# Attention values as fp32 products in column groups, and the fp16 part of the expert weights on ScalarE, in a decoder block

**Profile.** The page is one execution under the profiler, slowest core; times in us unless marked ns, Lnnn a source line. Parts: engine busy times, 40 slices in busy tenths (PEclk is TensorE's granted clock), DMA queues, the critical chain, the costliest instruction groups (busy, mean ns, idle before and its releaser), DMA issues. The chain is left out here.

```text
span 1723.0 us, 32776 instructions
## 1 busy us (share of the span) xinstructions
PE 1213.8 (70%) x9312; PEld 724.2 (42%) x9321; DVE 1057.6 (61%) x2640; ACT 609.9 (35%) x1074; POOL 962.9 (56%) x671
## 2 busy tenths in 40 slices
PE   0957675558675477745763204999999999999998
PEld 0435443335333254323542202555555555555554
DVE  3379666987777887679957614444444444445443
ACT  2126144054431361431614202433433344434443
POOL 1179435782436853357914463565665665666664
PEclk9975688656896657977566556999999999999999
DMA  7455315551245530256410266887887887877776
GB/s 240 136 187 178 104 38 153 183 183 56 54 75 188 185 131 25 46 133 213 158 38 0 58 123 185 179 201 193 191 212 187 189 211 191 195 160 145 131 142 93
DMA packets 158839, 245.11 MB, mean 142 GB/s; under 512 B 22176, under 2 KB 99040, under 8 KB 158736
## 3 DMA queue, kind: packets, MB, share of 16 engines
q1 hardware_dynamic: 113328, 151.78, 29.4%
q0 software_dynamic: 41104, 84.24, 24.7%
q10 hardware_dynamic: 4352, 8.45, 1.5%
HBM read 142.21 MB, written 90.24 MB: 135 GB/s over the span
## 5 line engine op out<-in xcount | busy, mean ns | idle before, releaser
L1189 POOL DMA_INDIRECT out<-y,idx_s x160 | 254.2, 1589 | 202.6 <-issue 80.4
L1449 PE MATMUL ps<-wbuf,hT 128*128 (+1 forms) x800 | 216.2, 382 | 0.0
L1426 PE MATMUL ps<-wbuf,xT 128*128 x640 | 210.3, 329 | 0.2 <-issue 0.2
L1427 PE MATMUL ps<-wbuf,xT 128*128 x640 | 210.1, 328 | 0.0
L1428 PE MATMUL ps<-wbuf,xT 128*128 x640 | 210.0, 328 | 0.0
L1341 DVE SCALAR_TENSOR_TENSOR h<-th,ps 128x192 f32<-128x192 f32 x160 | 56.5, 353 | 226.6 <-ACT th L1205 226.6
L750 DVE TENSOR_TENSOR p_lo<-p,p_hi 128x1280 f16<-128x1280 f32 x64 | 180.5, 2823 | 23.9 <-ACT p_hi L501 14.8
L1175 POOL DMA_INDIRECT xg<-x_rows,idx_g x160 | 156.9, 981 | 65.7 <-issue 31.7
L1205 ACT ACTIVATE th<-ps 128x192 f32<-128x192 f32 x160 | 52.8, 330 | 310.1 <-PE ps L1428 310.1
L386 POOL DMA_INDIRECT table<-pay,pos x128 | 125.0, 977 | 41.3 <-issue 41.3
L403 POOL TENSOR_TENSOR wst<-fw,wscb 128x1536 f16<-128x1536 f32 x28 | 82.9, 2962 | 86.7 <-DMA split_w<-wst 47.5
(11 more groups left out here) (256 smaller groups left out, 2959.0 us busy)
## 6 DMA issues: line engine op xcount, KB each, us to landing
wbuf<-split_w SPq DMA_DIRECT2D x224, 160.0 KB
split_w<-wst SPq DMA_DIRECT2D x28, 768.0 KB, 5.6
split_w<-wst SPq DMA_DIRECT2D x28, 512.0 KB, 3.8
fw<-w SPq DMA_DIRECT2D x28, 384.0 KB, 3.4
fw<-v SPq DMA_DIRECT2D x28, 384.0 KB, 4.4
act<-w SPq DMA_DIRECT2D x28, 256.0 KB, 3.3
act<-w SPq DMA_DIRECT2D x56, 128.0 KB, 3.6
xa<-x_in SPq DMA_DIRECT2D x4, 1024.0 KB, 9.7
```

The source lines that it names most:

```text
L1189: nc.gpsimd.indirect_dma_start(out, bass.IndirectOffsetOnAxis(ap=idx_s[:, r:r + 1], axis=0), y[:, r, :], None, compute_op=ALU.add).then_in ...
L1426: nc.tensor.matmul(o, hi, w_hi, start=(k == 0), stop=False)
L1427: nc.tensor.matmul(o, hi, w_lo, start=False, stop=False)
L1449: m = nc.tensor.matmul(ps[:, Y + p, :], l, r, start=(n == 0), stop=(n == 4))
```

**Starting point.**

- median of 3 runs: 1726.07 us (1725.61 to 1729.82)
- the profiled execution: 1724.87 us, its span 1723.0 us
- granted TensorE clock, mean of the span: 0.822
- busy: PE, DVE, ACT, POOL: 1213.8, 1057.6, 609.9, 962.9 us
- L750 DVE p_lo, 64 times: 180.5 us busy, 2823 ns each
- L498 ACT exp to fp32, 64 times: 79.2 us busy, 1238 ns each
- L403 and L405 POOL, 28 times each: 82.9 and 104.0 us busy, 2962 and 3713 ns each

**Reference program.**

```python
def attn(x, wq, bq, wk, bk, wv, bv, wo, bo):
    q, k, v = heads(x @ wq + bq), heads(x @ wk + bk), heads(x @ wv + bv)
    scores = jnp.einsum('bhqd,bhkd->bhqk', q, k) / jnp.sqrt(jnp.float32(hd))
    scores = scores + (bias + causal)[None]
    attn = jax.nn.softmax(scores, axis=-1)
    out = jnp.einsum('bhqk,bhkd->bhqd', attn, v)
    return out.transpose(0, 2, 1, 3).reshape(B, S, D) @ wo + bo

x = x + attn(_layernorm(x), ...)
x = x + expert_forward(_layernorm(x), fside, ctx)   # int8 smooth-quantised linear, silu gate, linear
x = x + moe(_layernorm(x), wg, w1, v1, w2)          # E = 32, top 8, F = 192
```

**Modification.** The probabilities stay fp32 and are not split. For each key block, the 32 fp32 value columns of a head are stationary in one group of 32 columns of the array, and the probabilities move. Two heads of a pair have two groups, and two more products of the same probabilities with a stationary tile `hot` of zeros and ones (in the other two groups) add the row sums, which stay in bank 7 over all pairs. The result comes out transposed, so the sixteen transposes ahead of the output projection go. After the last pair VectorE takes one reciprocal of 128x512, four fp32 products with `sel` spread it over the rows of each head, and VectorE scales. ScalarE copies the values out of PSUM. The value projection is kept in fp32 (`v32`), without a split. The probabilities have four buffers instead of two. The fp16 part of the expert weights is a ScalarE copy, two experts ahead of the first row maxima, one between them and one after every second pair; GpSimd keeps the remainders. The loop over pairs is unrolled.

```diff
+        "c_hot": np.tile(((np.arange(32)[None, :] == np.arange(HG)[:, None]) | (np.arange(32)[None, :] >= HG)).astype(np.float32)[None], (P, 1, 1)),
+        "c_sel": np.stack([(i[:, None] == (32 * ((i[None, :] // 32 + 2) % 4) + g)).astype(np.float32) for g in range(HG)], 1),
...
-        v_hi = sb("v_hi", [P, NT, H, HD + 1], F16)
-        v_lo = sb("v_lo", [P, NT, H, HD], F16)
+        v32 = sb("v32", [P, NT, D], F32)
         mx = sb("mx", [P, NT, H], F32)
         m_row = sb("m_row", [H // 2, 2, S], F16)
-        p32, p_hi, p_lo = sb("p32", [P, 2, PCOLS], F32), sb("p_hi", [P, 2, PCOLS], F16), sb("p_lo", [P, 2, PCOLS], F16)
-        rden = sb("rden", [P, 2, NT], F32)
+        p32 = sb("p32", [P, 4, PCOLS], F32)
+        rden, hot, sel = sb("rden", [P, S], F32), sb("hot", [P, HG, HD], F32), sb("sel", [P, HG, P], F32)
...
                 with pool.Fori(0, EB) as n:
 
-                    pool.wait_ge(ew13_ld.sem, ew13_ld.at(b, 2) + 32 * n)
-                    pool.wait_ge(ew13_st.sem, ew13_st.at(b, 0) + 16 * n)
-                    pool.wait_ge(x3_st.sem, x3_st.at(b, 0))
-                    nc.gpsimd.tensor_tensor(wst13[:, :, 0, :], w13f[:, :, :], none(KD, 2 * F), ALU.add).then_inc(ew_hi.sem, 1)
                     pool.wait_ge(ew_hi.sem, ew_hi.at(b, 1) + 2 * n)
                     nc.gpsimd.tensor_tensor(wst13[:, :, 1, :], w13f[:, :, :], wst13[:, :, 0, :], ALU.subtract).then_inc(ew_lo13.sem, 1)
-                    pool.wait_ge(ew2_ld.sem, ew2_ld.at(b, 3) + 48 * n)
-                    pool.wait_ge(ew2_st.sem, ew2_st.at(b, 0) + 16 * n)
-                    nc.gpsimd.tensor_tensor(wst2[:, :, 0, :], w2f[:, :, :], none(2, D), ALU.add).then_inc(ew_hi.sem, 1)
                     pool.wait_ge(ew_hi.sem, ew_hi.at(b, 2) + 2 * n)
                     nc.gpsimd.tensor_tensor(wst2[:, :, 1, :], w2f[:, :, :], wst2[:, :, 0, :], ALU.subtract).then_inc(ew_lo2.sem, 1)
...
-                        nc.scalar.copy(v_hi[:, n - 8, :, 0:HD], bank[FILL[n % 2]].rearrange("p (h d) -> p h d", h=H)).then_inc(v_hi_ok.sem, 1)
+                        nc.scalar.copy(v32[:, n - 8, :], bank[FILL[n % 2]]).then_inc(v_ok.sem, 1)
...
+            def weights_hi(b, n):
+
+                act_e.wait_ge(ew13_ld.sem, ew13_ld.at(b, 2) + 32 * n)
+                act_e.wait_ge(ew13_st.sem, ew13_st.at(b, 0) + 16 * n)
+                if n == 0:
+                    act_e.wait_ge(x3_st.sem, x3_st.at(b, 0))
+                nc.scalar.copy(wst13[:, :, 0, :], w13f[:, :, :]).then_inc(ew_hi.sem, 1)
+                act_e.wait_ge(ew2_ld.sem, ew2_ld.at(b, 3) + 48 * n)
+                act_e.wait_ge(ew2_st.sem, ew2_st.at(b, 0) + 16 * n)
+                nc.scalar.copy(wst2[:, :, 0, :], w2f[:, :, :]).then_inc(ew_hi.sem, 1)
+
             def maxima_rows(b):
 
+                weights_hi(b, 0)
+                weights_hi(b, 1)
                 for g in range(2):
+                    if g == 1:
+                        weights_hi(b, 2)
...
             def batch(b, more):
-                def exponentials(b, hp, first):
+                def exponentials(b, hp):
                     for i in range(2):
-                        if not first:
-                            act_e.wait_ge(elo_ok.sem, elo_ok.at(b, i - 1) + 2 * hp)
-                        act_e.wait_ge(st_mm.sem, st_mm.at(b, i + 1) + 2 * hp)
+                        h = 2 * hp + i
+                        act_e.wait_ge(st_mm.sem, st_mm.at(b, h + 1))
+                        if hp > 1:
+                            act_e.wait_ge(pv_mm.sem, pv_mm.at(b, hp - 1))
                         src = ps[:, 3 * i:3 * i + 3, :].rearrange("p a c -> p (a c)")[:, 0:PCOLS]
-                        nc.scalar.activation(p32[:, i, :], src, ACT.Exp, scale=float(SCALE)).then_inc(e32_ok.sem, 1)
-                        if not first:
-                            act_e.wait_ge(pv_mm.sem, pv_mm.at(b, i - 1) + 2 * hp)
-                        nc.scalar.activation(p_hi[:, i, :], src, ACT.Exp, scale=float(SCALE)).then_inc(ehi_ok.sem, 1)
-                exponentials(b, 0, True)
-                with act_e.Fori(1, PAIRS) as hp:
-                    exponentials(b, hp, False)
-                halves_hi(b, 0, (0, 1, 2, 3), t_mm, t_hi_ok)
+                        nc.scalar.activation(p32[:, h % 4, :], src, ACT.Exp, scale=float(SCALE)).then_inc(e_ok.sem, 1)
+
+                def outputs(b, hp):
+                    g, r = hp // 2, 64 * (hp % 2)
+                    act_e.wait_ge(pv_mm.sem, pv_mm.at(b, hp + 1))
+                    nc.scalar.copy(o32[r:r + 64, g, :], bank[6][r:r + 64, :]).then_inc(o_ok.sem, 1)
+
+                exponentials(b, 0)
+                act_e.wait_ge(r_pos.sem, r_pos.at(b, 0))
+                for hp in range(1, PAIRS):
+                    exponentials(b, hp)
+                    outputs(b, hp - 1)
+                    if hp % 2 == 1:
+                        weights_hi(b, 3 + hp // 2)
+                outputs(b, PAIRS - 1)
+                for g in range(HG):
+                    act_e.wait_ge(norm_ok.sem, norm_ok.at(b, g + 1))
+                    nc.scalar.copy(t_hi[:, g, :], o32[:, g, :]).then_inc(t_hi_ok.sem, 1)
                 if more:
-                    halves_hi(b + 1, 0, (4, 5, 6, 7), ta_mm, ta_hi_ok)
+                    halves_hi(b + 1, (4, 5, 6, 7), ta_mm, ta_hi_ok)
...
-                    else:
-                        dve.wait_ge(v_hi_ok.sem, v_hi_ok.at(b, n - 8 + 1))
-                        nc.vector.tensor_tensor(v_lo[:, n - 8, :, :], bank[FILL[n % 2]].rearrange("p (h d) -> p h d", h=H),
-                                                v_hi[:, n - 8, :, 0:HD], ALU.subtract).then_inc(v_lo_ok.sem, 1)
...
             def batch(b, more):
-                def remainder(b, h, i, first=False):
-
-                    if not first:
-                        dve.wait_ge(pv_mm.sem, pv_mm.at(b, -1) + h)
-                    dve.wait_ge(ehi_ok.sem, ehi_ok.at(b, 1) + h)
-                    nc.vector.tensor_tensor(p_lo[:, i, :], p32[:, i, :], p_hi[:, i, :], ALU.subtract).then_inc(elo_ok.sem, 1)
-
-                def normalised(b, hp, i):
-
-                    dve.wait_ge(pv_mm.sem, pv_mm.at(b, i + 1) + 2 * hp)
-                    o = bank[6 + i][:, 0:NT * (HD + 1)].rearrange("p (t c) -> p t c", t=NT)
-                    nc.vector.reciprocal(rden[:, i, :], o[:, :, HD]).then_inc(rec_ok.sem, 1)
-                    dve.wait_ge(rec_ok.sem, rec_ok.at(b, i + 1) + 2 * hp)
-                    dst = o32[:, :, :].rearrange("p t (g i d) -> p t g i d", i=2, d=HD)[:, :, bass.ds(hp, 1), i, :].rearrange("p t a d -> p t (a d)")
-                    nc.vector.tensor_tensor(dst, o[:, :, 0:HD],
-                                            rden[:, i, :].unsqueeze(2).to_broadcast([P, NT, HD]), ALU.mult).then_inc(norm_ok.sem, 1)
-
-                remainder(b, 0, 0, True)
-                remainder(b, 1, 1, True)
-                with dve.Fori(0, PAIRS - 1) as hp:
-                    normalised(b, hp, 0)
-                    remainder(b, 2 * hp + 2, 0)
-                    normalised(b, hp, 1)
-                    remainder(b, 2 * hp + 3, 1)
-                normalised(b, PAIRS - 1, 0)
-                normalised(b, PAIRS - 1, 1)
-                halves_lo(b, 0, (0, 1, 2, 3), t_hi_ok, t_lo_ok)
+                dve.wait_ge(pv_mm.sem, pv_mm.at(b, PAIRS))
+                nc.vector.reciprocal(rden[:, :], bank[7]).then_inc(den_ok.sem, 1)
+                dve.wait_ge(o_ok.sem, o_ok.at(b, PAIRS))
+                for g in range(HG):
+                    dve.wait_ge(sel_mm.sem, sel_mm.at(b, g + 1))
+                    nc.vector.tensor_tensor(o32[:, g, :], o32[:, g, :], bank[g], ALU.mult).then_inc(norm_ok.sem, 1)
+                for g in range(HG):
+                    dve.wait_ge(t_hi_ok.sem, t_hi_ok.at(b, g + 1))
+                    nc.vector.tensor_tensor(t_lo[:, g, :], o32[:, g, :], t_hi[:, g, :], ALU.subtract).then_inc(t_lo_ok.sem, 1)
...
-            def scores_T(b, h, i, first=False):
-
-                if not first:
-                    pe.wait_ge(ehi_ok.sem, ehi_ok.at(b, -1) + h)
+            def scores_T(b, h):
+
+                if h > 1:
+                    pe.wait_ge(e_ok.sem, e_ok.at(b, h - 1))
                 for j in range(NT):
                     bk_, c = divmod(POFF[j], 512)
-                    o = ps[:, 3 * i + bk_, c:c + S - j * P]
-                    nc.tensor.matmul(o, one_head(kop, KM, h, j * P, (j + 1) * P), one_head(qop, KM, h, j * P, S), start=True, stop=False)
+                    o = ps[:, 3 * (h % 2) + bk_, c:c + S - j * P]
+                    nc.tensor.matmul(o, kop[0:KM, h, j * P:(j + 1) * P], qop[0:KM, h, j * P:S], start=True, stop=False)
                     n = nc.tensor.matmul(o[:, 0:P], eyeb[:, :], mask_kq[:, :], start=False, stop=True)
                 n.then_inc(st_mm.sem, 1)
 
-            def values(b, h, i, first=False):
-
-                pe.wait_ge(elo_ok.sem, elo_ok.at(b, 1) + h)
-                if not first:
-                    pe.wait_ge(norm_ok.sem, norm_ok.at(b, -1) + h)
```

(101 more changed lines are left out.)

**Predicted.** VectorE's remainders were taken to bound the attention. Pairs 48 us, start 4 and end 10 make 62 instead of 74.8, about 52 us less over four batches; v_lo adds 6, about 58 in all: 1668 us, range 1632 to 1715.

**After the run.** The edit saved 3.9% of the run time.

| | kernel before | kernel after |
|---|---|---|
| median | 1727.94 us (4 runs) | 1659.50 us (4 runs, 1655.01 to 1666.42) |
| ratio, 95% interval | | 0.9608 (0.9567 to 0.9648) |
| span of the profiled execution | 1723.0 us | 1660.5 us |
| granted clock, mean | 0.822 | 0.879 |
| busy DVE, POOL, ACT | 1057.6, 962.9, 609.9 us | 831.0, 777.4, 618.0 us |

What follows compares the result with a forecast made beforehand.

Steps and rivals of the forecast that it cites:

- VectorE's remainders bound the attention: Attention of one batch, 74.8 us: sixteen p_lo subtractions keep VectorE busy 43.2 us, 2.70 us each, with ScalarE 22.5 us behind.
- The four column groups run side by side: TensorE's fp32 products of a pair: four streams overlap, at most 4.3 us, so 7.3 us with scores at the low clock.
- The rival that the groups run in turn: Value products: four streams of 2.8 us, 12.5 us a pair with scores, stage 110 us, total about 1866; slower given 0.14.
- 6 us a pair, set by the chain of the expert weights in ScalarE: Loop over pairs: 11.6 us an expert, four inside the loop, so 5.8 us a pair, taken as 6 us, 48 us.
- 10 us for reciprocal, selection products, scaling and halves: End of each attention, after the pairs: these operations together were to take 10 us of the stage's 62 us.
- 13 us less in each of four attentions, 52 us: Attention of each of four batches: 62 us instead of 74.8, about 13 us less, 52 us in all.
- 6 us from the missing v_lo: Sixteen v_lo of the run, 0.69 us each: their removal may give half of their 11 us, 6 us more.

**Why the prediction was right in the total, and where its steps missed.**

The forecast was 1668 us, 58 us less than before, in a range of 1632 to 1715; 1659.5 us was measured, 68 us less. That the total came so close is in part luck, as the steps below show. The main cause of the gain is one that the forecast did not name: **GpSimd holds VectorE far less.** It still does now and then: ahead of the loop of the second batch two operations of 128x1024 take 2.69 and 3.03 us instead of 1.22. With GpSimd's operations on the expert weights cut to a column, and nothing else changed, the kernel before fell to 1614.6 us (ratio 0.9397), and with the new value products on top to 1609.3 us (0.9341); the intervals overlap. With the fp16 part of the weights moved to ScalarE and the old value products kept, it took 1669.7 us (0.9689); with the new value products and GpSimd's work kept, 1656.0 us (0.9611); with both, 1659.5 us (0.9608). Each ratio is to the kernel before measured beside that run (1718.1 to 1727.9 us):

| | GpSimd makes both parts | fp16 part on ScalarE | GpSimd's work cut |
|---|---|---|---|
| old value products | 1 | 0.9689 | 0.9397 |
| new value products | 0.9611 | 0.9608 | 0.9341 |

The new products are worth 3.9% beside GpSimd's full work, 0.8% beside half of it and 0.6% beside none. They remove the VectorE operations that GpSimd blocks; moving the weights removes part of what blocks them. Both cures treat the same wait, and so they do not add up. A second reason shows in the profiled executions, where the times of the four attentions and of the three stretches between them are, in us:

| | four attentions | three stretches between |
|---|---|---|
| kernel before | 286.4 | 472.3 |
| only the fp16 part on ScalarE | 242.8 | 452.6 |
| only the new value products | 211.2 | 473.3 |
| both, the kernel after | 231.4 | 445.7 |
| old value products, GpSimd's work cut | 190.3 | 454.5 |
| new value products, GpSimd's work cut | 185.0 | 449.9 |

Once the value products are new, moving the fp16 part makes the attentions 20 us longer, since ScalarE now waits in them for the store of the weights, and the stretches between 28 us shorter, where GpSimd no longer holds VectorE's routing operations and ends its own work sooner (with only the new products VectorE stands 23.5 us behind it after the first attention). The clean comparison is the last two rows: with nothing held and nothing added to ScalarE the new products give 5 us in the attentions.

The Trainium skill, in "SBUF — State Buffer", section "SBUF: two separate sides", states that VectorE and GpSimd share a port pair that is locked, not divided: the one that starts first has it for its whole instruction, where VectorE's operation has two SBUF inputs and GpSimd's reads SBUF, or VectorE's runs in a two-port mode. The traces agree: a 128x128 multiplication with both operands in SBUF took 2.65 us until GpSimd's operation ended, and 0.29 us in the kernel after, while the operation next to it with a PSUM operand took 0.28 us in both. Which of VectorE's operations ran in a two-port mode no run here shows.

Step by step:

- **"VectorE's remainders bound the attention."** The place was right and the reason half right. The sixteen subtractions of a batch took 2.70 us each, of which only 1.49 us were their own; the rest, 19 us in a batch, was GpSimd. The forecast took 2.70 us as the price of the work. The rows that told otherwise stood in the timeline of the kernel before: the last four of the batch, after GpSimd's last operation on the weights, took 1.49 us each. The strongest alternative cause was thus left out of the forecast, and a forecast of the two halves one by one would have failed: by this reasoning the moved weights alone were expected at 1690 to 1715 us, and 1669.7 was measured.
- **"The four column groups run side by side."** Right. Sixteen products in 2.3 us; with the same products ordered group by group 6.9 us, and 1751.5 us in all. The forecast bounded the sixteen by 4.3 us at the low clock; the stage ran at 0.87 of the full clock instead of 0.52. The rival that the groups run in turn was priced too high: 2.8 us for one head's or one row sum's four products at the full clock, and 1866 us in all, a price that no run shows. Ordered by group they took about 1.7 us (6.9 divided by four).
- **"6 us a pair, set by the chain of the expert weights in ScalarE."** Right in size and cause: in the second batch seven pairs took 43.6 us, 6.2 us each, and the copies of successive experts start 11.9 to 12.5 us apart (11.6 forecast). With the four experts' copies taken out of ScalarE's loop seven pairs took 28.7 us. The sum counted eight such pairs and 4 us of start, 52 us; from the first scores to the reciprocal it was 45.4 us, since the products end there, ahead of the last expert's copies (375.4 to 379.5).
- **"10 us for reciprocal, selection products, scaling and halves."** 11.9 us in the second batch (375.2 to 387.1). The reciprocal of 128x512 alone is 3.36 us.
- **"13 us less in each of four attentions, 52 us."** 9.8, 17.5, 16.3 and 11.4 us, 55.0 in all.
- **"6 us from the missing v_lo."** (`v_lo` is the fp16 remainder of the value projection.) The term was of the wrong kind. Between the attentions 26.6 us went, 9 us each time; about 5 us of that are the two routing operations that no longer wait for GpSimd, and the rest was not traced. The stretch in which the four v_lo of the second batch stood (257.7 to 288.2 us) lost only about 0.5 us.
- **Two losses were not in the sum.** The first attention starts 8.3 us later: ScalarE waits for the weights' store ahead of the row maxima, and the second row of maxima leaves at 121.4 us instead of 109.6. And the part behind the last attention is 10.8 us longer; 6.3 us lie between the end of the routing and the first gather of the experts (82.1 us instead of 75.8). This second loss is not a fixed price of the change: with the products only put in another order, the same code behind the last attention took 850.7 us (860.0 in the kernel after, 849.2 before) and the step to the first gather 74.9 us. Its cause is open.

The losses (19.1 us) nearly cancel what the attention and the stretches between gave beyond the forecast (81.6 against 58), which is why the total lay so near; neither side of that balance was in the forecast.

How the clock shares in this was not separated. The granted clock of the attention rose from 0.52 to 0.87 (0.78 with the old value products and GpSimd's work cut). In that cut kernel TensorE's waits for the subtractions fell from 79.8 to 16.6 us over the run, and in the kernel after the subtractions are gone.

**What to carry to other kernels.**

When GpSimd and VectorE both work on SBUF operands, compare the shortest and the longest duration of the same VectorE operation before pricing it: 1.49 against 4.0 us here. If they differ, look whether GpSimd is at work beside the long ones. If it is, as here, taking work from either engine relieves the same wait: here 3.1% and 3.9%, and 3.9% together. Work moved to an engine that runs in order brings its waits along: the copies cost ScalarE 2.5 us an expert, 10 us a batch, and their waits another 10 us. A place where that engine has slack on both sides of the wait should be better; this was not tried.

**What the hardware showed that was not expected.**

- VectorE's reciprocal of 128x512 from PSUM took 3.36 us, beside 0.69 us for a multiplication of the same shape.
- Eight casts of 128x4 took 0.66 us, or 7.22 us beside GpSimd: small operations, with one operand in SBUF, wait too. A reduction of 128x1024 in SBUF took 1.22 us beside GpSimd and without it.
- GpSimd is slowed as well: its subtraction of 128x1536 took 3.09 us, and 4.23 us beside VectorE's subtractions.
- fp32 products with 32 stationary columns and 512 moving ones: the next step of the four groups starts after 0.88 us (344.26, then 345.14), for all four together. The Trainium skill, in "TensorE: Matmul & The Clock Gate", section "Part 3: Packing small matmuls — row/col tiling", has tiles of different positions run side by side and start a few ns apart; the trace agrees, with 344.26 and 344.27. With the same products ordered by group the sixteen took 6.9 us instead of 2.3, so the order of issue matters.
